# Taking the products that only occupy the tensor engine out of a GRU, attention and expert kernel

## The chip, the cores and the metric

One Trainium2 chip, all 8 cores (two dies: cores 0 to 3 and 4 to 7). Time is the device time of the slowest core in microseconds. The cores do not talk to each other: each computes its own stripe of the output from its own inputs.

## The reference, cut to what matters

```python
def reference(x, cond, ...):                       # x: (2, 1024, 256), fp32
    # 1. a GRU over the 1024 steps of each sequence, hidden state 256
    #    gi = sigmoid([x, h] @ W + W_b); r, u = gi[:, :H], gi[:, H:]
    #    c = tanh([x, r*h] @ U + U_b);   h = u*h + (1-u)*c
    # 2. causal attention over the GRU's states: 16 query heads, 4 key/value heads,
    #    64 per head, a slope per head times (query - key), softmax, Wo
    x = x + attention(gru(x, cond, W, W_b, U, U_b), Wq, Wk, Wv, Wo, angle, log_slopes)
    # 3. v + a, with a = v through a wavelet and a gate per column: a scale of each column
    f = cond2(x, cond, ...)
    # 4. 8 experts of rank 64, the best 2 by a softmax of their logits
    logits = f @ Wg.T + bg
    return x + sum over the best 2 of gate * (gelu(f @ W1[e].T) @ W2[e].T) * 2
```

## The kernel before, in words

Four cores share one sequence: each runs the whole GRU over its 1024 steps (the GRU is repeated on the four), and then takes every fourth row (256 rows) through attention, the residual and the experts. Everything is written out by hand as one program per engine with semaphores; there is no scheduler, so the order in the code is the order on each engine.

**GRU phase** (`gru_phase`, tensor engine program `run_pe` at L1161). The sequence is cut into 64 chunks of 16 steps, all chunks side by side in the columns. Three rough passes over half chunks find each chunk's start (`fine_pass`, to about 88 us), `evaluate` (L1366) takes all gates at the path found, and two linear passes (`linear_pass`, L1413 ff.; `off` is the deviation from the path) run 16 steps each in a serial chain. One step goes from `off_c` of VectorE to the tensor engine (`add_off`, L1411, four products at L1223), to ScalarE (`off`, L746) and VectorE (`off_rh` L1024, `off_r` L1026, `off_u` L1027, `off_z` L1029, `off_c` L1031) with products between them. A step issues 24 products of 64 columns, four of 128 columns, and in three of four steps one of 256 columns of the next quad. Then VectorE compares both passes and the tensor engine adds the comparison up over the partitions (`check`, L1464, product at L1467). `until_settled` (L386) reads the verdict on every engine and branches over a slow repeat pass that these inputs don't need.

**Attention phase** (`attention_phase`, tensor engine program `run_pe`, L1903). Products with `select` (L2039) pick the core's own rows; `side` (L1906) projects keys, queries and values; `maximum` (L1940) computes scores only for the row maxima, which VectorE reduces (L1780); `row` (L1953) turns the maxima into a row of the queries. 48 tiles follow: `score` (L1963), two exponentials on ScalarE (L1712, L1713), the fp16 remainder on GpSimd (L1653), `use` (L1981) three tiles later. After them come `outputs` (Wo, L1998), `mixture` (router logits and first expert weights, L2010), the router on VectorE (L1858 to L1888), the turn of the weights (L2072), their spread over the hidden columns (L2079), and last the second expert weights (L2092): 24 products for each half of the rows, then VectorE adds the residual (L1900) and SyncE stores.

**The products in question.** Each phase has a helper:

```python
def keep_warm(count, bank=...):
    for _ in range(count):
        MM(bank[0:HD, 0:GROUPS * HD], v_hi[:, 0, 0, HD:2 * HD], v_hi[:, 0, :, HD:2 * HD], start=True, stop=True)
```

It multiplies a 128x64 piece of `v_hi` with 256 columns of it into a PSUM bank whose content nobody reads at that time. It has no semaphore, in or out, and no data depend on it. (`add_zeros`, L1253, six products of zeros in the first rough pass, has a like purpose and stays.) It is L1166 in the GRU phase and L2034 in the attention phase. The calls: 10 products ahead of each of the two linear passes (L1419), 8 ahead of and 8 behind the verdict's product (L1479, L1481), 8 on either side of the first `row` (L2046, L2048), 12 behind `mixture` while the router runs (L2069), 4 behind the turn (L2075), and 11 ahead of the last products (L2084). Their sum is 36 in the GRU phase and 43 in the attention phase.

Of the kernel before, what the change touches and what calls it, by code (L numbers as in the profile page):

```python
# [48 lines left out]
HEADS, GROUPS, HD = 16, 4, 64  # L49
# [109 lines left out]
def gru_phase(nc, ctx, sems, ins, kept):  # L159
# [14 lines left out]
    start = sb("start", wide)  # L174
# [75 lines left out]
    banks = [ctx.enter_context(nc.psum_tensor(f"gru_bank{i}", [P, 512], F32)) for i in range(8)]  # L250
# [910 lines left out]
    def run_pe(pe):  # L1161
        MM = nc.tensor.matmul
        def keep_warm(count, bank=banks[0]):

            for _ in range(count):
                MM(bank[0:HD, 0:GROUPS * HD], kept.v_hi[:, 0, 0, HD:2 * HD], kept.v_hi[:, 0, :, HD:2 * HD], start=True, stop=True)  # L1166

# [245 lines left out]
        def linear_pass(number):  # L1413
# [4 lines left out]

            keep_warm(10, r_bank[1])  # L1419
            if number == 0:  # L1420
# [57 lines left out]
        linear_pass(1)  # L1478
        keep_warm(8)  # L1479
        check()  # L1480
        keep_warm(8)  # L1481
        until_settled(pe, "pe", last_pass)

# [3 lines left out]
def attention_phase(nc, ctx, sems, out, kept):  # L1487
# [415 lines left out]
    def run_pe(pe):  # L1903
# [126 lines left out]

        def keep_warm(count, bank=s_bank[1]):

            for _ in range(count):
                MM(bank[0:HD, 0:GROUPS * HD], v_hi[:, 0, 0, HD:2 * HD], v_hi[:, 0, :, HD:2 * HD], start=True, stop=True)  # L2034

# [9 lines left out]
        take(before_tiles[:-1])  # L2045
        keep_warm(8)  # L2046
        take(before_tiles[-1:])
        keep_warm(8)  # L2048

# [18 lines left out]

        keep_warm(12, y_bank[1])  # L2069
        pe.wait_ge(weight_split, 1)  # L2070
# [3 lines left out]
        mm.then_inc(weight_turned, 1)  # L2074
        keep_warm(4, y_bank[1])  # L2075
        pe.wait_ge(weightT_set, 1)
# [5 lines left out]
        for q in range(QB):  # L2082
            if q == 0:
                keep_warm(11, y_bank[1])  # L2084
            products = ((kept.w2T_hi, mixed_hi), (kept.w2T_lo, mixed_hi), (kept.w2T_hi, mixed_lo))
            pe.wait_ge(mixed_hi_set, q + 1)
            for i, (w, mix) in enumerate(products):
                if mix is mixed_lo:
                    pe.wait_ge(mixed_split, q + 1)
                for k in range(KT):  # L2090
                    for m in range(MT):
                        mm = MM(by_tile(out_bank[q], KT)[:, k, :], w[:, m, P * k:P * (k + 1)], mix[:, q, m, :],  # L2092
                                start=(i == 0 and k == 0 and m == 0), stop=True, skip_group_check=True)
            mm.then_inc(out_sums, 1)
# [71 lines left out]
```

## Time and profile before

| | |
|---|---|
| runs of the kernel before | 287.88 us median of 3 (287.35 to 288.48) |
| the profiled execution | 287.26 us, span of its slowest core (core 3) 285.4 us |
| spans of the 8 cores | 282.4 to 285.4 us |
| mean granted clock of the 8 cores | 0.958 to 0.976 |
| busy on core 3 | PE 233.9 us (82%), DVE 207.6 (73%), ACT 172.2 (60%), POOL 113.0 (40%) |
| products on PE | 2475 |

The span runs from a core's first to its last instruction; 1.9 us of the execution's own time lie around it. PE is the tensor engine (PEld its weight loads), DVE VectorE, ACT ScalarE, POOL GpSimd, SP SyncE. The granted clock is a share of full speed: 1.00 is 2.4 GHz and 0.50 is 1.2 GHz, and no stretch of the trace shows another level. A product's record holds its latency, so back-to-back products overlap in the records: the spacing of starts is what a product costs in a stream. "[idle before <-X]" is the time that the engine stood idle before a row and what ended it.

### The profile page before, as it was taken

The page shows a single profiled execution, that of the slowest core. Times are in us where ns is not written, and L with a number is a line of the kernel's source. Part 1 is how long each engine was busy: PE and PEld are TensorE (multiplying, and loading weights), DVE is VectorE, ACT ScalarE, POOL GpSimd, SP SyncE. Part 2 cuts the span into 40 slices and gives each one's busy share as a digit, 9 for nine tenths or more (in the row PEclk, how much of TensorE's full clock was granted, in tenths as well). Part 3 has the DMA queues.
Part 4 walks back from the last instruction along what each step waited for, and adds up shares of the span by engine and source line. Part 5 has one row for each costly group of instructions (what it writes and reads, how often), then busy time and mean ns, then how long its engine had stood idle before and what let it go on. Part 6 is the DMA issues. An engine that isn't in the chain of part 4 may idle for free. (4 is left out here: it accounts for less than half of the span.)

```text
span 285.4 us, 6494 instructions; the slowest of 8 cores (282.4 to 285.4 us)
## 1 busy us (share of the span) xinstructions
PE 233.9 (82%) x2475; PEld 157.3 (55%) x2475; DVE 207.6 (73%) x556; ACT 172.2 (60%) x411; POOL 113.0 (40%) x190
## 2 busy tenths in 40 slices
PE   0288798998999999898989829699769969978886
PEld 0036565665657877677777624445335434533775
DVE  3277766777888999967767723984996986864664
ACT  2736565675776676445379523457857956879431
POOL 3374302211000004755455600134675996869100
PEclk9999999999999999999999998968997995999999
DMA  6789200000000000000000000000000000000001
GB/s 127 221 229 306 64 2 0 3 0 2 1 2 0 3 0 2 3 2 2 2 2 2 3 6 6 0 0 2 0 0 0 3 0 0 2 0 2 2 2 38
DMA packets 7643, 7.47 MB, mean 26 GB/s; under 512 B 2358, under 2 KB 6134, under 8 KB 7606
## 3 DMA queue, kind: packets, MB, share of 16 engines
q1 hardware_dynamic: 6768, 6.20, 8.0%
q10 hardware_dynamic: 838, 0.79, 0.8%
q8 instruction: 22, 0.36, 0.5%
q14 instruction: 15, 0.12, 0.2%
HBM read 6.73 MB, written 0.26 MB: 24 GB/s over the span
## 5 line engine op out<-in xcount | busy, mean ns | idle before, releaser
L1653 POOL TENSOR_TENSOR probs_lo<-probs,probs_hi 128x512 f16<-128x512 f32 (+3 forms) x48 | 43.9, 923 | 43.7 <-ACT probs_hi L1713 40.4
L1780 DVE TENSOR_REDUCE peak<-att_bank 128x1 f32<-128x512 f32 (+3 forms) x48 | 25.4, 546 | 11.4 <-PE att_bank L1950 10.1
L1712 ACT ACTIVATE probs<-att_bank 128x512 f32<-128x512 f32 (+3 forms) x48 | 23.7, 494 | 15.3 <-PE att_bank L1977 9.4
L1713 ACT ACTIVATE probs_hi<-att_bank 128x512 f16<-128x512 f32 (+3 forms) x48 | 23.6, 492 | 0.0
L1947 PE MATMUL att_bank<-k_a,q_a 67*128 67x512 f16 (+3 forms) x48 | 16.8, 361 | 8.0 <-DVE peak L1780 7.5
L746 ACT ACTIVATE off<-gru_bank 128x128 f16<-128x128 f32 x32 | 8.9, 278 | 22.6 <-PE gru_bank L1411 19.6
L1807 DVE RECIPROCAL share<-prob_sums 128x128 f32<-128x128 f32 x16 | 14.7, 937 | 6.0 <-ACT prob_sums L1695 5.9
L1974 PE MATMUL att_bank<-q_a,k_a 97*128 97x512 f16 (+3 forms) x48 | 17.3, 361 | 1.9 <-ACT q_a L1685 1.2
L1175 PE MATMUL gru_bank<-xT_hi,w_hi 128*128 128x512 f16 x24 | 8.1, 490 | 12.5 <-ACT w_hi L588 12.5
L1247 PE MATMUL gru_bank<-fine_t,w_hi 128*128 128x128 f16 x168 | 13.0, 220 | 6.3 <-DVE fine_t L948 1.9
L1024 DVE SCALAR_TENSOR_TENSOR off_rh<-gru_bank,by_r 128x128 f16<-128x128 f32 x32 | 9.3, 290 | 11.8 <-PE gru_bank L1223 11.8
L1995 PE MATMUL att_bank<-probs_hi,v_hi 128*128 128x512 f16 (+3 forms) x48 | 16.7, 347 | 0.8 <-POOL probs_lo L1653 0.8
L1975 PE MATMUL att_bank<-q_b,k_b 128*128 128x512 f16 (+3 forms) x48 | 17.1, 357 | 0.0
L1995 PE MATMUL att_bank<-probs_lo,v_hi 128*128 128x512 f16 (+3 forms) x48 | 16.7, 349 | 0.0
L1995 PE MATMUL att_bank<-probs_hi,v_lo 128*128 128x512 f16 (+3 forms) x48 | 16.6, 347 | 0.0
L550 POOL MEMSET miss_sq<- 128x256 f32 x1 | 0.3, 316 | 40.7 <-DVE off_r L1026 40.7
L1247 PEld LDWEIGHTS gru_bank<-fine_t,w_hi 128*128 128x128 f16 x168 | 9.4, 98 | 10.0 <-DVE fine_t L948 3.1
L1239 PE MATMUL gru_bank<-xp_hi,ident 128*128 128x256 f16 x72 | 14.5, 272 | 0.1
L1223 PE MATMUL gru_bank<-off,w_hi 128*128 128x64 f16 x128 | 9.3, 195 | 5.7 <-ACT off L746 3.1
L1947 PEld LDWEIGHTS att_bank<-k_a,q_a 67*128 67x128 f16 x48 | 4.9, 103 | 15.1 <-DVE peak L1780 10.5
L1247 PE MATMUL gru_bank<-fine_uh,w_hi 128*128 128x128 f16 x160 | 12.2, 219 | 0.0
L1247 PEld LDWEIGHTS gru_bank<-fine_rh,w_hi 128*128 128x128 f16 x92 | 5.2, 98 | 12.0 <-DVE fine_rh L889 4.7
(347 smaller groups left out, 791.5 us busy)
## 6 DMA issues: line engine op xcount, KB each, us to landing
xT<-in_xT SPq DMA_DIRECT2D x2, 512.0 KB, 7.6
wo_raw<-in_woT SPq DMA_DIRECT2D x2, 512.0 KB, 8.7
w_raw<-in_W ACTq DMA_DIRECT2D x1, 512.0 KB, 8.9
w_raw<-in_W SPq DMA_DIRECT2D x1, 512.0 KB, 5.2
wq_raw<-in_wqT SPq DMA_DIRECT2D x1, 512.0 KB, 8.3
w_raw<-in_w1T SPq DMA_DIRECT2D x1, 512.0 KB, 7.9
w_raw<-in_w2T SPq DMA_DIRECT2D x1, 512.0 KB, 10.0
w_raw<-in_U ACTq DMA_DIRECT2D x1, 256.0 KB, 9.2
```

The source lines that it names most:

```text
L1024: V.scalar_tensor_tensor(out=off_rh[:, :, :], in0=sums(r_bank, l), scalar=-1 / WSCALE, in1=by_r[:, :, l, :], op0=ALU.mult, op1=ALU.mult).t ...
L1239: yield MM(bank[n % 2][:, 256 * m:256 * (m + 1)].rearrange("p (s a j) -> p s a j", s=2, a=HALVES), kept.ident16[:, :], xp_hi[:, KT * g + m ...
L1247: mm = MM(dst[:, m, :], w_hi[:, KT + k, g * D + m * P:g * D + (m + 1) * P], of(k), start=False, stop=True, skip_group_check=True)
L1653: G.tensor_tensor(tile_view(probs_lo[r], t), tile_view(probs[r], t), tile_view(probs_hi[r], t), ALU.subtract).then_inc(probs_split, 1)
L1712: A(tile_view(probs[r], t), tile, ACT.Exp, scale=SCORE_SCALE)
L1713: A(tile_view(probs_hi[r], t), tile, ACT.Exp, scale=SCORE_SCALE).then_inc(probs_set, 1)
L1780: V.tensor_reduce(peak[:, c, g, qb:qb + 1], m_bank[turns.index(("max", i)) % 2][:, 0:max_width(i)], AX.X, ALU.max).then_inc(peak_done, 1)
L1807: V.reciprocal(share[half][:, step, :], prob_sums[half][:, step, :]).then_inc(share_set, 1)
L1947: mm = MM(dst[:, 0:width], q_a[0:67, g, qb, :, :].rearrange("p h i -> p (h i)"), k_a[0:67, g, HALF_T * c:HALF_T * c + width], start=True, ...
L1974: MM(dst, k_a[0:97, g, keys], q_a[0:97, g, queries, :, :].rearrange("p b h i -> p (b h i)"), start=True, stop=False)
L1975: mm = MM(dst, k_b[:, g, keys], q_b[:, g, queries, :, :].rearrange("p b h i -> p (b h i)"), start=False, stop=True)
L1995: mm = MM(dst, v[:, kb, g, :], tile_view(p[r], t), start=(kb == 0 and i == 0), stop=True, skip_group_check=True)
```

## The change

All calls of `keep_warm` and both helpers are taken out. Nothing else is moved: no semaphore, buffer, transfer or other engine's program is touched.

```diff
--- before.py
+++ after.py
@@ -1160,10 +1160,6 @@
 
     def run_pe(pe):
         MM = nc.tensor.matmul
-        def keep_warm(count, bank=banks[0]):
-
-            for _ in range(count):
-                MM(bank[0:HD, 0:GROUPS * HD], kept.v_hi[:, 0, 0, HD:2 * HD], kept.v_hi[:, 0, :, HD:2 * HD], start=True, stop=True)
 
 
         pe.wait_ge(warm_set, 1)
@@ -1416,7 +1412,6 @@
             for _ in rest_products(0):
                 pass
 
-            keep_warm(10, r_bank[1])
             if number == 0:
                 pe.wait_ge(rest_set, QUADS - 1)
             pe.wait_ge(off_start_set, number + 1)
@@ -1476,9 +1471,7 @@
         evaluate()
         linear_pass(0)
         linear_pass(1)
-        keep_warm(8)
         check()
-        keep_warm(8)
         until_settled(pe, "pe", last_pass)
 
     return Programs(run_sync, run_pool, run_act, run_dve, run_pe)
@@ -2028,10 +2021,6 @@
             for op, i in ops:
                 (maximum if op == "max" else row)(i)
 
-        def keep_warm(count, bank=s_bank[1]):
-
-            for _ in range(count):
-                MM(bank[0:HD, 0:GROUPS * HD], v_hi[:, 0, 0, HD:2 * HD], v_hi[:, 0, :, HD:2 * HD], start=True, stop=True)
 
 
         for h, hist in enumerate((hist_hi, hist_lo)):
@@ -2043,9 +2032,7 @@
         for j in range(AHEAD):
             side(j)
         take(before_tiles[:-1])
-        keep_warm(8)
         take(before_tiles[-1:])
-        keep_warm(8)
 
         side(AHEAD)
         for t in range(len(tiles)):
@@ -2066,13 +2053,11 @@
         for q in range(QB):
             mixture(q)
 
-        keep_warm(12, y_bank[1])
         pe.wait_ge(weight_split, 1)
         for q in range(QB):
             mm = MM(turn_bank[0:LOW_ROW + EXPERTS, P * q:P * (q + 1)], weight_split16[:, q, 0:LOW_ROW + EXPERTS], ident16[:, :],
                     start=q == 0, stop=True, skip_group_check=True)
         mm.then_inc(weight_turned, 1)
-        keep_warm(4, y_bank[1])
         pe.wait_ge(weightT_set, 1)
         for q in range(QB):
             for m in range(MT):
@@ -2080,8 +2065,6 @@
                         weightT[0:LOW_ROW + EXPERTS, P * q:P * (q + 1)], start=m == 0, stop=True, skip_group_check=True)
             mm.then_inc(weight_sums, 1)
         for q in range(QB):
-            if q == 0:
-                keep_warm(11, y_bank[1])
             products = ((kept.w2T_hi, mixed_hi), (kept.w2T_lo, mixed_hi), (kept.w2T_hi, mixed_lo))
             pe.wait_ge(mixed_hi_set, q + 1)
             for i, (w, mix) in enumerate(products):
```

## Rows read from the trace of the kernel before

**Rows 1.** Spans of two cores, with mean granted clock.

```profile
core 0: 284.9 us, clock 0.958
...
core 4: 282.4 us, clock 0.976
```

**Rows 2.** The page: the chain that ended last, and the granted clock in 40 slices.

```profile
PEclk9999999999999999999999998968997995999999
...
DVE 17%; PE 16%; issue 3%; ACT 3%; POOL 1%; POOLq 0%
```

**Rows 3.** Stretches of core 3: length, busy time (count) per engine, granted clock, DMA.

```profile
167.20:171.40 4.20, 0.00 (x0) 0.00 (x0) 0.11 (x1) 1.49 (x2) 0.00 (x0) 0.91 0.04 10
183.60:185.60 2.00, 0.02 (x1) 0.00 (x0) 1.94 (x5) 1.30 (x3) 1.04 (x1) 1.00 0.00 0
204.00:206.00 2.00, 0.04 (x1) 0.00 (x0) 1.94 (x4) 1.95 (x5) 1.53 (x4) 1.00 0.00 0
```

**Rows 4.** All keep-busy products of both phases: count, ns shortest/median/longest, first and last start.

```profile
L1166 PE MATMUL gru_bank<-v_hi x36: 272/273/297, 107.9 to 166.8; 128*64 128x256 f16 x36
...
L2034 PE MATMUL att_bank<-v_hi x43: 272/273/297, 179.4 to 279.6; 128*64 128x256 f16 x43
```

**Rows 5.** Timeline of core 3, start of the first linear pass: start, us, instruction [idle before].

```profile
107.93 1.28 PE L1166 MATMUL gru_bank<-v_hi 128*64 128x256 f16 x10
...
109.14 0.23 PE L1424 MATMUL gru_bank<-rest_up,ident 128*128 128x128 f16 x1
...
109.59 0.29 DVE L1024 SCALAR_TENSOR_TENSOR off_rh<-gru_bank,by_r 128x128 f16<-128x128 f32 x1
```

**Rows 6.** Timeline of core 3, start of the second linear pass.

```profile
136.54 1.28 PE L1166 MATMUL gru_bank<-v_hi 128*64 128x256 f16 x10
...
137.14 0.29 DVE L1053 TENSOR_TENSOR rest_up<-rest_up,move 128x128 f16<-128x128 f16 x1
...
137.75 0.23 PE L1424 MATMUL gru_bank<-rest_up,ident 128*128 128x128 f16 x1
```

**Rows 7.** Timeline of core 3, engine PE: 256-column products back to back at half clock.

```profile
193.86 0.42 PE L1929 MATMUL att_bank<-wkv_hi,hist_hi 128*128 128x256 f16 x1
194.07 0.42 PE L1929 MATMUL att_bank<-wkv_lo,hist_hi 128*128 128x256 f16 x1
```

**Rows 8.** Timeline of core 3 around the verdict.

```profile
164.01 1.06 PE L1166 MATMUL gru_bank<-v_hi 128*64 128x256 f16 x8
...
166.04 1.06 PE L1166 MATMUL gru_bank<-v_hi 128*64 128x256 f16 x8
...
171.41 1.89 PE L2039 MATMUL att_bank<-hist_hi,select 128*128 128x256 f16 x4 [4.30 <-issue]
```

**Rows 9.** Timeline of core 3, first scores.

```profile
180.84 1.06 PE L2034 MATMUL att_bank<-v_hi 128*64 128x256 f16 x8
...
181.97 0.28 PE L1929 MATMUL att_bank<-wkv_hi,hist_hi 128*128 128x256 f16 x1
...
185.63 0.39 PE L1947 MATMUL att_bank<-k_a,q_a 67*128 67x512 f16 x1 [2.01 <-DVE peak L1780]
```

**Rows 10.** Attention phase of core 0, then of core 4; columns as in Rows 3.

```profile
171.03:284.86 113.83, 95.68 (x709) 56.47 (x709) 81.74 (x174) 70.17 (x158) 57.54 (x71) 0.90 0.01 4
...
171.65:282.39 110.74, 92.02 (x709) 55.08 (x709) 81.21 (x174) 70.01 (x158) 57.42 (x71) 0.94 0.01 4
```

**Rows 11.** Timeline of core 3, the router and the last products.

```profile
275.38 1.50 PE L2034 MATMUL att_bank<-v_hi 128*64 128x256 f16 x12
...
277.16 0.29 PE L2072 MATMUL att_bank<-ident,weight_split 128*40 128x128 f16 x2 [0.28 <-DVE weight_split L1888]
...
278.47 1.39 PE L2034 MATMUL att_bank<-v_hi 128*64 128x256 f16 x11
...
279.83 0.62 PE L2092 MATMUL att_bank<-mixed_hi,w2T_hi 128*128 128x128 f16 x8
...
282.08 0.61 PE L2092 MATMUL att_bank<-mixed_lo,w2T_hi 128*128 128x128 f16 x8
```

## The prediction

> **What bounds the kernel now.** I read the page first: its chain of waits gives 17% to VectorE and 16% to PE and little to anyone else, so the work passes from engine to engine and no engine is a plain bound; its line of the granted clock has full tenths except in five of the slices behind the verdict, at about 171 us and later [rows 2]. Next I compared the cores, since all run the same program with its own luck in the clock: core 0 with a mean clock of 0.958 needs 284.9 us, core 4 with 0.976 needs 282.4 [rows 1]. From the first product of attention on it is 113.83 us against 110.74, with the same 709 products [rows 10]. The clock is the only thing that differs, so the loss can be priced: core 0 lacks 284.9 x 0.042 = 12.0 us of clock, which is 23.9 us at half; core 4 lacks 6.8, 13.6 us at half. 10.3 us more at half cost 3.1 us, **0.30 us per us at half** where PE shares the path with others.
>
> Then the stretches without products. PE was idle for 4.2 us behind the verdict and the clock fell in there, from 1.00 to a mean of 0.91 [rows 3]. It was idle for 2.0 us from 183.6 and again from 204.0, at full clock in both [rows 3]; behind the first the slice from 185.5 to 192.6 us stands at 6 tenths, behind the second the digits stay at 9 [rows 2]. So an idle stretch of 2 us among thin work can take the clock down and need not. A 256-column product costs 0.11 us at full clock (12 of them in 1.50 us, the last one's latency of 0.27 in it [rows 4, 11]) and 0.21 at half [rows 7].
>
> **The change part by part.** It removes 36 + 43 = 79 products of 0.11 us [rows 4], 8.7 us of PE's time, with their 79 weight loads. It adds nothing, no wait either. What a removed product gives back is the time for which something already released stood behind it; what it costs is clock.
>
> *First linear pass.* Ten products run from 107.93, and the pass's first product starts at 109.14 [rows 5]. It could start 1.2 us sooner. But VectorE reaches its first operation of the pass, L1024, at 109.59 with no idle time ahead of it [rows 5]: it comes straight from `by_r` and `aim`, which don't need PE. So the gain is 0, between 0 and 1.2. PE idles for about 1.2 us instead, after dense work, then thin products. Dense work on one side makes a fall unlikely on one core, but the slowest of eight counts: I take 0.3 us, about half of the price of a fall as worked out next.
>
> *Second linear pass.* Ten products from 136.54 with 1.28 us; VectorE's corrected start is done at 137.14 + 0.29 = 137.43, PE takes it at 137.75 [rows 6]. With 0.05 us for the hand-over it is 137.49: **0.26 us gained**, surely. The pass then takes (164.01 - 137.75) / 16 = 1.64 us a step [rows 6, 8]. A step streams 24 x 64 + 4 x 128 + 256 = 2304 columns, 0.96 us at 2.4 GHz and 1.92 at 1.2. At half clock a step thus can't take less than 1.92 and takes some 2.05 with its hand-overs, 0.4 us more. Here thin steps lie on both sides of 1 us of idleness, so a fall is likely. I take that half clock lasts two steps, 0.8 us, at odds of 4 in 5: 0.65. Net +0.4 us; ends -0.26 and +2.
>
> *Verdict.* The eight before end before the verdict's product is due; of the eight behind it the last ends at 166.04 + 1.06 = 167.1, and PE's next product comes 4.30 us later, waiting for nothing that the profile shows [rows 8]. The four others have branched meanwhile, so this restart is PE's own; the clock falls in it in spite of the products. I take 0. If PE's branch starts only when they are through, up to 0.5 us is gained; if the clock falls sooner and attention's first products start at half on cores where they don't now, up to 0.8 is lost (3 us at 0.30).
>
> *First scores.* The second eight start at 180.84 and end at 181.9; the next product starts at 181.97, released by VectorE, not by them [rows 9]: no gain. Without the sixteen, PE does some 1 us of products in the 4 us before that, and then meets the idle 2.01 us ahead of 185.63 [rows 9], the one behind which the clock falls today [rows 2, 3]. I expect the fall ahead of 182. Six products of 256 columns and the first score (512 + 512 + 128) then cost 6 x 0.11 + 2 x 0.21 + 0.05 = 1.1 us more, which the 2.01 us idle swallow: PE waits there for VectorE's maxima. Behind 185.63 the code's order has 512, 2 x 384 + 128, 256 + 128 and 2 x 256 + 128 columns, 2432 in all, 1.0 us more at half with no cover, since VectorE takes the maxima as they come. Add 0.3 for a chance of one in three that the clock also stays down for some 3 us longer (0.9 at 0.30). **+1.3 us**; ends 0.2 and 2.1 (7 us at 0.30).
>
> *Router and last products.* Each of the three groups ends before what follows is released: `weight_split` at 277.16 has its own 0.28 us wait behind the twelve, and the last 48 products start at 279.83, once ScalarE has `mixed_hi` [rows 11]. No gain. Without the 27, PE has ten short products between 275.4 and 279.8, less than 0.6 us of streaming in 4.4 us, like the idleness behind the verdict, in which the clock did fall [rows 3, 8]. Here nothing hides PE: the last 48 products stand between `mixed_hi` and the store. They are spaced (282.08 - 279.83) / 40 = 0.056 us at 128 columns [rows 11]; at 1.2 GHz 128 columns take 0.107. All at half: 48 x 0.051 = 2.4 us, and 0.3 for the turn and the spread. If the clock falls only shortly before or comes back before the end, a third of it is saved. I take **+2.3 us**; ends 1.2 and 2.7. One rule here speaks for less. The Trainium skill (TensorE: Matmul & The Clock Gate, Back-to-back issue gap) puts a stream of weight load and 128-column product at about 81 ns each at full clock. By that half clock would add 26 ns and not 51, an estimate of 1.2 us for this stage. The rows have 56 ns with weight loads between, so the 2.4 stands.
>
> Sum: 0.3 + 0.4 + 0 + 1.3 + 2.3 = **4.3 us**. Against the profiled execution's own 287.26 (span 285.4 and 1.9 around it) that is 291.6; the median shown is 0.6 above that execution, so I say **292.2 us**.
>
> **Rivals.** *Little of it shows* (0.17). A fall comes late or ends soon, as behind 204.0 us [rows 3]: the last products lose 1.2, the first scores 0.2 to 0.5, the passes nothing: 289.6. Against it stand the 4.4 us at the router. A page takes this side: the Trainium skill (TensorE: Matmul & The Clock Gate, What's actually happening) says the penalty of getting up to speed is under 1% of a typical kernel's span, at most 2.9 us here by that estimate. [rows 1, 10] show more than that between two cores with the same work, so I give it no more.
>
> *No change* (0.08): the removed products were too light to hold the clock, or the idle stretches too short to lose it; then only 0.26 us is left, 287.6.
>
> *Faster* (0.04): the removed products were a queue ahead of real ones. PE works in order; if at the first pass the first product, and not VectorE's queue, sets the start, 1.2 us come back, with 0.26 at the second and 0.5 at the verdict's branch: 2.0 us, 285.9. It decides if L1024 moves ahead of 109.3 while the clock line keeps its nines. For it: the 1.2 us are there [rows 5]. Against it: VectorE has no idle time there, and it needs the clock to hold in all five places.
>
> *Worse* (0.09): in a linear pass the clock falls and stays down, because the thin steps never bring it back. One whole pass at half is 16 x 0.4 = 6.4 us: 298. Against it: stretches at half last a few us in the rows, then full clock returns, and a step at half has PE streaming nearly all the time.
>
> **How the numbers follow.** The forecast has 0.62. Range: 289.2 (the cheap case nearly whole) to 295.4 (high ends of scores and router and a second fall in a pass, 7.5 us); outside lie the no-change, the faster and the worst case and a little more. A measurement of this kernel tells about 0.5% from no change, 286.4 to 289.3. Faster is the one rival, 0.04; same is no change and the lowest edge of the cheap case, 0.09; slower 0.87.
>
> **What would show it.** No L1166 and L2034 rows; the last 48 products at about 0.107 us spacing over most of their length; half clock from about 181 us on and not from 187; the second pass's first product 0.05 us behind `rest_up`, then steps of 2 us at half clock; the first pass's L1024 where it was. Wrong: the clock line full at the router, or L1024 sooner by 1 us, or a linear pass longer than 28 us.

## The result, and the profile after

The changed kernel takes **291.38 us** (median of four runs, 290.46 to 292.54), the kernel before 288.15 (287.35 to 288.48) in the same session: a ratio of 1.0123, with a 95% interval of 1.0096 to 1.0150. The profiled execution has 291.73 us and a span of 289.9. The forecast was 292.2 in a range of 289.2 to 295.4. Medians here and below are over all executions, while ratios and intervals leave out the slow ones, in which one die lagged at a lower clock.

First the cores' spans and clocks, to be laid beside [rows 1]:

```profile
core 0: 288.5 us, clock 0.923
core 1: 289.9 us, clock 0.929
...
core 4: 286.6 us, clock 0.946
...
core 6: 284.2 us, clock 0.958
```

Seven of the eight cores have lost clock, and the best one, core 6, stands at 0.958, where it and the worst of the others stood before. Then the two lines of the page that answer to [rows 2]:

```profile
PEclk9997999999999999999799977669987995999997
...
PE 16%; DVE 16%; ACT 4%; issue 4%; POOL 1%; POOLq 0%; DVEq 0%
```

The first 7 has nothing to do with the change: it is a stretch of core 1 at half clock at 23.4 us, in the rough pass, where no product was removed. One core has the like at 22 us in a kernel below that keeps all 79 products (`one_port_fill`). Core 1 starts its first linear pass at 110.9 us, the others at 108.8 to 109.8. The next 7, alone among nines, is the second linear pass; 7, 7, 6, 6 are the verdict and the first scores, where the same slices of [rows 2] have 9, 8, 9, 6; the 7, 9, 9, 5 in the later tiles stood there before; and the last digit, a 7 for a 9, is the router.

**The linear passes.** The timeline of core 4, start of the first pass, a core on which the clock held (against [rows 5]):

```profile
107.87 0.22 PE L1419 MATMUL gru_bank<-rest_up,ident 128*128 128x128 f16 x1
...
109.14 0.26 ACT L746 ACTIVATE off<-gru_bank 128x128 f16<-128x128 f32 x1
...
109.59 0.28 DVE L1024 SCALAR_TENSOR_TENSOR off_rh<-gru_bank,by_r 128x128 f16<-128x128 f32 x1
```

PE starts the pass 1.3 us before ScalarE takes its result, and VectorE reaches L1024 0.80 us behind L1013, the instruction ahead of it; in the kernel before it is 0.84 on the same core. Nothing was gained, because nothing had waited for the ten products. The second pass, on core 1 (against [rows 6]):

```profile
138.92 0.29 DVE L1053 TENSOR_TENSOR rest_up<-rest_up,move 128x128 f16<-128x128 f16 x1
...
139.27 0.23 PE L1419 MATMUL gru_bank<-rest_up,ident 128*128 128x128 f16 x1 [0.88 <-DVE rest_up L1053]
```

Here PE stands idle for 0.88 us and starts 0.06 us behind the value that it waits for. In [rows 6] it was 0.32 behind it: 0.26 us is gained. Stretches of the same view as [rows 3] show the price on the cores where the clock fell, core 1 in the second pass:

```profile
139.50:142.80 3.30, 3.22 (x47) 2.54 (x43) 2.39 (x10) 1.76 (x5) 1.37 (x4) 0.50 0.00 0
```

The granted clock is 0.50 of full speed, the lower of the two levels, and PE is busy for 3.22 of 3.30 us with 47 products, where core 4 at full clock is busy for 3.01 us with 64 in the same window. Core 3 has the like from 111.9 to 115.2 in the first pass. It happened on three of the eight cores in each pass, once, for 3.4 us, and then full clock came back.

**The verdict and the first scores**, core 1:

```profile
170.20:177.00 6.80, 3.55 (x9) 1.99 (x10) 0.11 (x1) 1.23 (x2) 0.00 (x0) 0.50 0.04 10
177.20:183.60 6.40, 4.29 (x30) 2.08 (x28) 5.18 (x12) 4.54 (x8) 0.00 (x0) 1.00 0.00 0
184.00:194.00 10.00, 9.07 (x40) 4.87 (x40) 8.38 (x17) 3.59 (x8) 2.73 (x3) 0.50 0.01 2
```

The clock falls at 170.2, is back at 177.0 and falls again at 183.8, for 10.2 us. The second fall begins at 181.7 to 184.2 us on seven cores and at 187.3 on core 4; in the kernel before it began at 186.5 to 189.3, and the two falls lasted 3.4 to 6.8 us each.

**The router and the last products**, core 1, first the stretch and then the timeline (against [rows 11]):

```profile
282.90:286.20 3.30, 3.30 (x35) 3.30 (x32) 1.48 (x3) 0.33 (x1) 0.00 (x0) 0.50 0.01 2
```

```profile
280.01 0.29 PE L2058 MATMUL att_bank<-ident,weight_split 128*40 128x128 f16 x2 [1.71 <-DVE weight_split L1881]
...
282.69 0.94 PE L2075 MATMUL att_bank<-mixed_hi,w2T_hi 128*128 128x128 f16 x8 [1.30 <-ACT mixed_hi L1740]
283.43 1.06 PE L2075 MATMUL att_bank<-mixed_hi,w2T_lo 128*128 128x128 f16 x8
284.28 1.06 PE L2075 MATMUL att_bank<-mixed_lo,w2T_hi 128*128 128x128 f16 x8
...
286.56 0.61 PE L2075 MATMUL att_bank<-mixed_lo,w2T_hi 128*128 128x128 f16 x8
```

PE is idle for 1.71 and 1.30 us ahead of the turn and of the last products. These are spaced (284.28 - 283.43) / 8 = 0.106 us, at half clock, and 0.06 in the last group, with full clock again. In [rows 11] all were spaced 0.056. The 48 take 4.5 us and not 2.9, on the path to the store.

**Stage by stage.** The ends of the stages are the starts of the same instructions in each core's trace: the first, 16th, 17th and 32nd L746 (`off`, the steps of the two passes), attention's first product (L2039, after: L2028), the ninth and the 48th exponential of the tiles (L1712), the logits (L1858) and the end of the last product. Each number is the mean of the eight cores of the profiled execution, in us; line numbers aside, all kernels of this study are read this way:

```
                   first  to the  second  to first  to 9th  9th to  to the  to last
                   pass   second  pass    product   tile    48th    logits  product
before             25.31   3.37   24.41    8.92     30.17   59.82   11.34    8.56
changed            25.89   3.11   24.71    8.74     30.60   60.40   11.35   10.39
no_router          25.31   3.37   24.42    9.04     29.94   59.13   11.34   10.27
no_linear          25.58   3.12   24.56    8.61     29.83   59.37   11.34    8.56
no_verdict         25.32   3.37   24.41    9.18     30.39   59.59   11.35    8.56
no_scores          25.32   3.37   24.41    9.01     30.44   59.92   11.34    8.56
thin               25.57   3.12   24.57    9.08     30.57   59.11   11.34   10.29
router_back        26.01   3.12   24.75    8.62     30.65   59.78   11.34    8.56
fill_only          25.31   3.37   24.43    8.78     28.78   62.45   11.34    8.56
better             25.31   3.12   24.45    9.19     29.13   62.41   11.34    8.56
one_port           25.31   3.37   24.41    9.24     30.54   54.57   11.34    8.56
one_port_fill      25.30   3.37   24.41    8.72     28.89   55.47   11.34    8.56
one_port_best      25.31   3.11   24.44    8.74     29.10   55.47   11.34    8.56
one_port_changed   25.80   3.12   24.65    8.55     30.47   54.84   11.35   10.15
```

Changed less before: +0.58, -0.26, +0.30, -0.18, +0.43, +0.58, 0 and +1.83, in sum 3.3 us. **More than half of the loss is the router's.** Of the +0.58 in the first pass 0.26 is no loss: its first step begins 0.26 us sooner, as PE no longer holds it up, while the next ones stay where VectorE puts them. Without it the stages lose 3.0 us.

### The profile page after: what moved, and what is told of

Read it like the earlier page. It is cut to its first block and busy times, and to the rows that moved or that the text cites. A ratio compares the mean times of both kernels' runs of the same rounds, so it can differ in the third digit from the quotient of the medians.

```text
span 289.9 us, 6336 instructions; the slowest of 8 cores (284.2 to 289.9 us)
## 1 busy us (share of the span) xinstructions
PE 229.8 (79%) x2396; PEld 154.6 (53%) x2396; DVE 208.4 (72%) x556; ACT 172.1 (59%) x411; POOL 112.8 (39%) x190
## 5 line engine op out<-in xcount | busy, mean ns | idle before, releaser
L1773 DVE TENSOR_REDUCE peak<-att_bank 128x1 f32<-128x512 f32 (+3 forms) x48 | 25.6, 547 | 11.5 <-PE att_bank L1943 10.1
L1940 PE MATMUL att_bank<-k_a,q_a 67*128 67x512 f16 (+3 forms) x48 | 18.0, 391 | 6.1 <-DVE peak L1773 5.6
L746 ACT ACTIVATE off<-gru_bank 128x128 f16<-128x128 f32 x32 | 8.9, 277 | 23.0 <-PE gru_bank L1407 20.5
L1967 PE MATMUL att_bank<-q_a,k_a 97*128 97x512 f16 (+3 forms) x48 | 17.9, 373 | 2.7 <-ACT q_a L1678 2.0
L1024 DVE SCALAR_TENSOR_TENSOR off_rh<-gru_bank,by_r 128x128 f16<-128x128 f32 x32 | 9.3, 290 | 11.8 <-PE gru_bank L1219 11.7
L1219 PEld LDWEIGHTS gru_bank<-off,w_hi 128*128 128x128 f16 x128 | 5.6, 99 | 12.2 <-ACT off L746 12.2
```

The source lines that it names most:

```text
L1219: mm = MM(dst[:, m, :], w[:, KT + k, g * D + m * P:g * D + (m + 1) * P], of[:, k, :], start=(fresh and m == k == 0), stop=True, skip_group ...
L1773: V.tensor_reduce(peak[:, c, g, qb:qb + 1], m_bank[turns.index(("max", i)) % 2][:, 0:max_width(i)], AX.X, ALU.max).then_inc(peak_done, 1)
L1940: mm = MM(dst[:, 0:width], q_a[0:67, g, qb, :, :].rearrange("p h i -> p (h i)"), k_a[0:67, g, HALF_T * c:HALF_T * c + width], start=True, ...
L1967: MM(dst, k_a[0:97, g, keys], q_a[0:97, g, queries, :, :].rearrange("p b h i -> p (b h i)"), start=True, stop=False)
```

## The experiments

Twelve kernels were run, each side by side with the kernel before. The first four take one part of the change out at a time.

**The router's 27 products removed, all others kept.**

```
-        keep_warm(12, y_bank[1])
         pe.wait_ge(weight_split, 1)
...
-        keep_warm(4, y_bank[1])
         pe.wait_ge(weightT_set, 1)
...
-            if q == 0:
-                keep_warm(11, y_bank[1])
```

> Only the 27 products around the router are taken out; the other 52 stay. Clock theory: the clock falls between the first expert weights and the last 48 products on every core, and these 48 run at 0.107 us spacing for most of their length. From the logits' first operation on VectorE to the core's end, 11.3 us before become 12.9 to 13.8 as in the changed kernel; the time goes up by 1.6 to 2.4 us, ratio 1.006 to 1.008, half or more of the whole loss. Rival (the loss of the whole change is made in the long phases ahead, and the end is hidden by VectorE and the store): within 0.5 us of the kernel before.

Measured: 289.12 us, ratio 1.0066 (1.0042 to 1.0089). All eight cores end the last product 1.6 to 2.3 us later, and the stages ahead of it stay within 0.4 us of the range that the cores of the kernel before have. Core 5, the first and the last group of the last products:

```profile
279.84 0.95 PE L2088 MATMUL att_bank<-mixed_hi,w2T_hi 128*128 128x128 f16 x8 [1.30 <-ACT mixed_hi L1747]
...
283.71 0.61 PE L2088 MATMUL att_bank<-mixed_lo,w2T_hi 128*128 128x128 f16 x8
```

The last group starts 3.87 us behind the first; in [rows 11] it was 2.25. The difference of 1.62 us is the whole of the loss on this core, 32 of the 48 products at 0.05 us more. This part is settled: it is on the path, it costs on every core, and by the ratios (0.66 of 1.23%) it is about half of what the change costs.

**The linear passes' twice ten products removed.**

```
-            keep_warm(10, r_bank[1])
             if number == 0:
```

> Only the ten products ahead of each linear pass are taken out. Clock theory: the second pass starts 0.26 us sooner; in most cores the clock falls near the start of the second pass and in some near the start of the first, and each fall costs 0.6 to 1.1 us in that pass. Slowest core 0.3 to 1.2 us later, ratio 1.001 to 1.004. Rival (products only stood in the way): 0.26 us or more faster, ratio 0.999 or less, and no half clock between 100 and 165 us.

Measured: 287.97 us, ratio 1.0031 (1.0006 to 1.0057). In its profiled execution seven of the eight cores keep full clock through both passes; there the second pass starts 0.26 us sooner and nothing is lost. Core 3 is the eighth:

```profile
139.80:143.20 3.40, 3.40 (x53) 3.02 (x52) 2.16 (x9) 1.46 (x4) 1.78 (x4) 0.50 0.00 0
```

Its second pass takes 25.3 us and not 24.4, 0.85 more, and it is the execution's slowest core, 285.2 us; but core 4, which had no such fall, needs 285.0. All executions have the span of every core: over the twelve of this kernel the mean core takes 283.5 us and the slowest 286.0, against 283.8 and 285.5 in the kernel before. So the mean core loses nothing and the slowest, which sets the time, loses some 0.5 us. That the slowest cores are those with a fall in a pass is argued from the profiled executions; the others have no trace.

**The verdict's sixteen removed.**

```
-        keep_warm(8)
         check()
-        keep_warm(8)
```

> Only the sixteen products around the verdict are taken out. Clock theory: nothing is lost, since the clock falls in PE's restart with and without them; the restart from the end of the second pass to the first product of attention gets up to 0.3 us shorter. Ratio 0.998 to 1.001. Rival (they shorten the half clock at the start of attention): first probabilities 0.8 us later after the first product, ratio 1.003.

Measured: 287.44 us, ratio 1.0008 (0.9981 to 1.0035). The half clock begins at 165.5 to 168 us and not at 169 to 172, which costs nothing by itself, since PE has nothing to do until attention's first products. One thing in this trace was not foreseen. On three of the eight cores (1, 5 and 6) these products start 9.9 to 10.3 us behind the second pass and not 8.4 to 8.9. PE on core 6, then on core 2:

```profile
173.13 1.89 PE L2037 MATMUL att_bank<-hist_hi,select 128*128 128x256 f16 x4 [6.67 <-issue]
```

```profile
171.31 1.89 PE L2037 MATMUL att_bank<-hist_hi,select 128*128 128x256 f16 x4 [4.98 <-issue]
```

The changed kernel has no such core, `better` below has two. What makes the restart longer there is open.

**The first scores' sixteen removed.**

```
         take(before_tiles[:-1])
-        keep_warm(8)
         take(before_tiles[-1:])
-        keep_warm(8)
```

> Only the sixteen products at the first scores are taken out. As predicted: clock falls at 181 to 184 us instead of 186 to 189 and 1.3 us are lost. As the changed kernel's trace reads: the fall comes sooner but full clock comes back no later, so that from the first product of attention to the ninth tile the slowest cores need about 30.6 us as before and the time stays within 0.5 us; only cores that had the short stretch at half before lose 1 us.

Measured: 288.36 us, ratio 1.0031 (0.9999 to 1.0062), which just holds no change. On seven of the eight cores the clock does what was forecast and falls at 180.7 to 183.6 us; on core 2 it falls at 186.9, as before. The same 10.2 us of core 0 in this kernel and in the kernel before:

```profile
180.70:190.90 10.20, 8.45 (x35) 4.49 (x36) 9.05 (x18) 3.69 (x8) 2.73 (x3) 0.50 0.00 0
```

```profile
180.70:190.90 10.20, 7.82 (x47) 4.48 (x46) 9.26 (x19) 3.69 (x8) 2.73 (x3) 0.82 0.00 0
```

All of it at half clock, where before it was 0.82 in the mean. VectorE was busy for 9.05 and for 9.26 of the 10.2 us, which speaks for PE having little of the path there. From attention's first product to the ninth tile the eight cores take 30.0 to 31.0 us; before, three took 29.4 and five 30.3 to 30.8. So no core is as fast there as three were, and the last ones, which set the time, are within 0.3 us of where they were. Part of the loss is given back: cores with 3.4 us at half behind the verdict reach the third exponential 17.4 to 17.7 us behind attention's first product, where four cores before had 16.4, but the ninth at 30.0 to 30.3 where three of those four had 29.4 and one 30.3: full clock returns no later than before.

The four ratios exceed 1 by 0.66, 0.31, 0.08 and 0.31%, 1.36% in sum, against 1.23% for the whole change: by the slowest core the parts add up within their intervals. By the mean of the eight cores they don't. By the spans of the executions that the ratios count, the four parts cost the mean core 1.5, -0.3, 0.1 and 0.4 us, 1.7 in sum, and the whole change takes it from 283.8 (284.2 in the profiled execution) to 287.7. So some of what the eight cores lose together is in none of the four, and where is open.

**All 79 products kept, with 8 moving columns and not 256.**

```
-                MM(bank[0:HD, 0:GROUPS * HD], v_hi[:, 0, 0, HD:2 * HD], v_hi[:, 0, :, HD:2 * HD], start=True, stop=True)
+                MM(bank[0:HD, 0:8], v_hi[:, 0, 0, HD:2 * HD], v_hi[:, 0, 0, HD:HD + 8], start=True, stop=True)
```

and the same in the helper of the first phase.

> The kernel before with all its 79 keep-busy products kept where they are, but each with 8 moving columns instead of 256, so that the tensor engine issues and fetches as many instructions, in the same order and into the same banks, and streams almost nothing in them. If the loss is the clock (my theory), this kernel loses what the changed one lost: a ratio of 1.008 to 1.015 to the kernel before, with the half clock from about 166 us on at the verdict, from about 182 on at the first scores and from about 277 to 282 at the router. If the loss has to do with the instructions themselves (their place in the queue, what is fetched behind them), it loses nothing: 0.997 to 1.003, with the half clock where it was before.

Measured: 290.05 us, ratio 1.0102 (1.0076 to 1.0127). All instructions are there, by the view of one line with its count and durations, and the clock falls all the same. The two lines and the page's clock:

```profile
L1166 PE MATMUL gru_bank<-v_hi x36: 172/173/216, 109.3 to 167.6; 128*64 128x8 f16 x36
```

```profile
L2034 PE MATMUL att_bank<-v_hi x43: 169/173/213, 180.9 to 280.1; 128*64 128x8 f16 x43
```

```profile
PEclk9997999999999999999999957659897997999987
```

Its row in the table is near that of the changed kernel, but for the passes, where no core fell in the first and one in the second, and for the later tiles; its mean core takes 285.7 us, between the kernel before and the changed one. So the loss of the time is not in the presence, the order or the fetching of instructions: with 256 columns each they keep the fall at the router off on all eight cores, with 8 on none.

**The changed kernel with the router's 27 put back.**

```
+        keep_warm(12, y_bank[1])
         pe.wait_ge(weight_split, 1)
...
+        keep_warm(4, y_bank[1])
         pe.wait_ge(weightT_set, 1)
...
+            if q == 0:
+                keep_warm(11, y_bank[1])
```

> The changed kernel with the router's 12, 4 and 11 products put back, the other 52 left out. Theory (the parts add up, and the router's are the only ones worth more than half a microsecond): 0.7% of the time comes back, so a ratio of 1.003 to 1.008 to the kernel before, and 11.3 to 11.4 us from the logits to the end with no half clock there. Rival (the parts depend on each other: what is lost upstream, by lateness or by a shifted clock, brings the fall at the router back): 1.009 or more.

Measured: 289.28 us, ratio 1.0063 (1.0039 to 1.0087). The last stage is 8.56 us on all cores again. What is lost upstream does not bring the fall at the router; and in the kernel without the 27 it came with nothing lost upstream.

**More keep-busy products, in the tiles.** If 0.30 us per us at half clock is right, then holding the clock where it still falls in the kernel before should pay.

```
+        FILL = {0: (2, 14), 10: (0, 14), 14: ("row", 9), 26: ("row", 12), 38: ("row", 8)}
...
             score(t)
-            take(beside[t])
+            fill(t)     # the same, with the products ahead of the named step, into s_bank[(t + 1) % 2]
```

> The kernel before with all its 79 products and 57 more of the same kind, in five gaps of the tensor engine in the attention tiles: 14 at tile 0 between its second and its third maximum, 14 at tile 10, 9 at tile 14, 12 at tile 26 and 8 at tile 38, each ahead of a product that waits there for the vector engine. Theory (the stretches at half clock cost about 0.3 us for each us wherever the engine has work, and there are six to ten such us left in the attention): the half clock at 187 to 192 us goes and the time falls by 1 to 3 us, ratio 0.990 to 0.996. Rival (the tiles wait for the exponentials, and the clock there costs nothing): 0.998 to 1.002 with the half clock gone. Second rival (the products delay the row and the maximum behind them): over 1.002.

Measured: 288.41 us, ratio 1.0050 (1.0029 to 1.0070), slower. The clock was held:

```profile
PEclk9999999999999999999999997999988999799999
```

The ninth tile comes 1.4 us sooner, as it should, and then 2.6 us are lost up to the 48th. Two rows of the timeline say where. At tile 14, core 3, the clock falls just then, and my nine products take 2.13 us:

```profile
212.71 2.13 PE L2049 MATMUL att_bank<-v_hi 128*64 128x256 f16 x9
...
212.97 0.17 DVE L1789 TENSOR_SCALAR peak<-peak_late 128x4 f16<-128x4 f32 x1
...
214.76 0.58 PE L1959 MATMUL att_bank<-ident,peak 128*1 128x128 f16 x4
```

The row's products behind them had their operand at 213.14 and start at 214.76, 1.6 us late. That is my second rival. On cores 2 and 5, where the clock did not fall there, the tiles behind the ninth take 61.4 us, on the others 62.7 to 62.9. And further on, core 4:

```profile
237.38 3.38 POOL L1653 TENSOR_TENSOR probs_lo<-probs,probs_hi 128x512 f16<-128x512 f32 x3
...
238.11 2.67 DVE L1789 TENSOR_SCALAR peak<-peak 128x4 f16<-128x4 f32 x1
...
241.94 0.39 PE L1947 MATMUL att_bank<-k_a,q_a 67*128 67x512 f16 x1 [1.82 <-DVE peak L1780]
```

VectorE's L1789 has four columns to scale and takes 2.67 us. It ends at 240.78, just behind the last of three instructions of GpSimd's that run back to back up to 240.76, and PE then waits 1.82 us for the maximum queued behind it. It takes 2.68 us at this place on all eight cores. The same instruction in the kernel before, on core 4 and then on core 0:

```profile
237.58 3.41 POOL L1653 TENSOR_TENSOR probs_lo<-probs,probs_hi 128x512 f16<-128x512 f32 x3 [0.50 <-ACT probs_hi L1713]
...
238.63 0.17 DVE L1789 TENSOR_SCALAR peak<-peak 128x4 f16<-128x4 f32 x1
```

```profile
240.11 1.15 POOL L1653 TENSOR_TENSOR probs_lo<-probs,probs_hi 128x512 f16<-128x512 f32 x1 [1.09 <-PE att_bank L1995]
240.21 1.08 DVE L1789 TENSOR_SCALAR peak<-peak 128x4 f16<-128x4 f32 x1
```

On core 0 it starts 0.10 us behind the start of a GpSimd instruction and ends 0.03 us behind that one's end. On core 4 GpSimd runs three in a row too, but L1789 starts about 0.1 us ahead of the end of the first (3.41 / 3 = 1.14 us each) and is through at once. So the length goes by where in GpSimd's work it starts, which is a cause that I had not seen. Why it waited for one instruction on core 0 and for three in the kernel with the 57 products is not shown: elsewhere it waited for one only, though another followed at once (0.84 us at 251.10 on core 0 of the kernel before). This instruction also differs between cores 0 and 4 of [rows 1, 10], from which I had priced the clock.

**The same with the change's parts that had seemed harmless**, 7 products ahead of the second pass and none at the verdict.

```
-            keep_warm(10, r_bank[1])
+            keep_warm(7 if number else 10, r_bank[1])
...
-        keep_warm(8)
         check()
-        keep_warm(8)
```

> As the kernel with the 57 products more, and two of the change's edits taken over where they were worth something or nothing: the second linear pass has 7 keep-busy products instead of 10 (so that they end before the values they stand ahead of, a gain of 0.26 us in the changed kernel), and the verdict's 16 are left out (nothing in the run without them). Theory: 0.2 to 0.3 us less than the kernel with the 57 products more, so a ratio of 0.989 to 0.996 to the kernel before. Rival: 7 products don't hold the clock in the second pass, and some cores lose 0.6 us there: no better than the kernel with the 57 products more.

Measured: 288.84 us, ratio 1.0063 (1.0042 to 1.0083): no better than the kernel with the 57 alone. The seven products do what they should (to the second pass it is 3.12 us on all cores, with full clock in it), but 0.26 us is less than what the tiles add or take. And leaving out the verdict's sixteen may not be harmless. In its profiled execution, on cores 0 and 2 attention's first products come 10.3 and 10.1 us behind the second pass, on the others 8.6 to 9.4, and these two are its slowest cores (287.8 and 287.2 us, the others 283.9 to 286.1).

**VectorE's two small steps replaced.** The Trainium skill (SBUF — State Buffer, Who interferes with whom) names a mechanism that fits the rows: VectorE and GpSimd share one pair of ports that one of them holds for a whole instruction; a `tensor_scalar` in its fast mode and an instruction with two SBUF inputs need it, a `tensor_reduce` does not. So the scaling and the joining of maxima become one reduction, and the factor moves to ScalarE, which copies the row in any case.

```
-            if half:
-                V.tensor_tensor(peak_late[:, g, :], peak[:, 0, g, blocks], peak[:, 1, g, blocks], ALU.max).then_inc(peak_joined, 1)
-                dve.wait_ge(peak_joined, g + 1)
-            V.tensor_scalar(peak16[:, g, blocks], peak_late[:, g, :] if half else peak[:, 0, g, blocks], -1 / PEAK_SCALE, None, ALU.mult
-                            ).then_inc(peak_set, 1)
+            V.tensor_reduce(peak16[:, g, blocks], peak[:, 0:half + 1, g, blocks].rearrange("p c b -> p b c"), AX.X, ALU.max).then_inc(peak_set, 1)
...
-              m_bank[turns.index(("row", i)) % 2][0:1, :], ACT.Copy).then_inc(row_set, 1)
+              m_bank[turns.index(("row", i)) % 2][0:1, :], ACT.Copy, scale=-1 / PEAK_SCALE).then_inc(row_set, 1)
```

> The kernel before, all its keep-busy products kept, with VectorE's two small steps on the maxima (TENSOR_TENSOR L1787 and TENSOR_SCALAR L1789, 4 columns each) replaced by one TENSOR_REDUCE that writes the fp16 maxima unscaled; the factor -1/32 moves into ScalarE's copy of the row. Theory (the TENSOR_SCALAR lasts 0.17, 0.60, 0.93, 1.08 or 2.68 us, as long as GpSimd's run of products that it falls into, and a reduction doesn't wait for GpSimd): every one of the eight lasts 0.16 to 0.25 us, the third and sixth included; the cores whose seventh lasted 1.08 us reach the logits 1 to 2.5 us sooner, ratio 0.990 to 0.996. Rival (the length is the vector engine's own, or the wait moves to the next of its instructions): 0.998 to 1.002.

Measured: **282.32 us, ratio 0.9827** (0.9801 to 0.9854), with every keep-busy product of the kernel before. The new instruction by count and ns (shortest, median, longest), and the page's busy times and clock:

```profile
L1786 DVE TENSOR_REDUCE peak<-peak x8: 156/159/162, 181.5 to 247.3; 128x4 f16<-128x4 f32 x4, 128x4 f16<-128x8 f32 x4
```

```profile
PE 231.0 (82%) x2475; PEld 156.6 (56%) x2475; DVE 202.7 (72%) x552; ACT 171.8 (61%) x411; POOL 114.0 (41%) x190
...
PEclk9999999999999999999999996886997999999999
```

All eight last 0.16 us, while GpSimd does the same work as before; so far that rule of the Trainium skill and the trace agree. The twelve instructions that they replace took 5.8 to 6.8 us on the eight cores, the eight take 1.3. From the ninth tile to the 48th the cores take 54.2 to 55.1 us, and no longer 58.6 to 61.1. The theory was right in kind and too small in size, 1.7% against the 0.4 to 1.0 expected: I had counted one instruction of the twelve. Part of the gain can be that there are four instructions and four hand-overs less, and that less of the tiles runs at half clock; this kernel doesn't tell these from the port.

The clock also stays up behind 217 us, without a product more. And here its price can be read with all of VectorE's small steps alike. From the ninth tile to the 48th, cores 0, 1, 4 and 6 have one stretch at half clock and take 54.9 to 55.1 us, the four others have none and take 54.2. Cores 1 and 2, the same 3.42 us:

```profile
213.82:217.24 3.42, 3.21 (x17) 1.78 (x18) 1.64 (x4) 2.33 (x7) 1.50 (x3) 0.50 0.00 0
```

```profile
213.82:217.24 3.42, 2.66 (x24) 1.44 (x23) 2.02 (x5) 2.54 (x8) 1.55 (x3) 1.00 0.00 0
```

0.8 us for 3.4 us at half is 0.23 us per us in this place. The kernel with the 57 products gives 0.25 at most ahead of the ninth tile: 1.4 us for the whole second fall, 5.5 us on the mean core.

**That replacement with the 57 products more, and with 7 products ahead of the second pass.** The edits are the ones above.

> The kernel with the 57 products more in the tiles, with the same replacement of the two small steps on VectorE. Theory (the clock in the attention is worth 2 to 3 us, as the 33rd tile's start shows in the kernel with the 57 products, and the one VectorE instruction of 2.68 us at 238 us took it all back): 3 to 4 us faster than with the 57 products alone, a ratio of 0.985 to 0.992 to the kernel before, and under that of the replacement alone by 0.003 or more. Rival (the tiles behind it are bound by GpSimd and VectorE anyway): no more than 0.002 under that of the replacement alone.

Measured: 281.61 us, ratio 0.9808 (0.9782 to 0.9833).

> As the kernel with the 57 products more and the replacement, and with 7 keep-busy products instead of 10 ahead of the second linear pass, so that they end before its values are there. Theory: 0.26 us less than without that, ratio 0.984 to 0.991. Rival (7 don't hold the clock in every execution): the same or up to 0.3 us more.

Measured: 281.57 us, ratio 0.9810 (0.9780 to 0.9840).

With the port out of the way the 57 products are no loss any more (ratio 1.005 alone, and 0.998 here, as 0.9808 / 0.9827), but what they bring, 0.2%, is within the intervals: 1.6 us gained up to the ninth tile, 0.9 lost after it, perhaps in part by the nine products at tile 14, which I didn't take out again. The seven products can't be told from ten. So the clock in the tiles was worth little here, where it was down for some 10 us only, and the replacement is the version to keep.

**The replacement in the changed kernel.**

> The changed kernel, without any keep-busy product, with the replacement of VectorE's two small steps by one reduction. Theory (the two effects are independent: the change's loss is the clock at the router, 0.7%, and 0.3 to 0.5% spread over the first tiles and the linear passes): as much over the replacement alone as the changed kernel is over the kernel before, 1.0 to 1.4%, so a ratio to the kernel before of 0.993 to 0.997. Rival (part of what the first scores lost was VectorE's instructions falling into other runs of GpSimd's, not the clock): 0.7 to 0.9% over the replacement alone, a ratio of 0.989 to 0.992.

Measured: 285.72 us, ratio 0.9961 (0.9936 to 0.9986), which is 0.9961 / 0.9827 = 1.0136 over the replacement alone, within some 0.4% by both intervals (an estimate). Of the difference 0.4 us, or 0.14%, lie outside the slowest core's span. So the change costs about as much with the small steps replaced as without: two effects that are independent within the intervals, and the loss of the change is not one of the port. The rival's 0.7 to 0.9% lies at the edge of that.

## Why the prediction was right, and where it was off

The time fell into the range, and the mechanism held: products that nothing waits for were the reason why the clock stayed up where real work came next. The sum was too large. It forecast 4.3 us over a median of 287.88, and measured were 3.2 us over 288.15; that the two times are only 0.8 us apart is in part the luck of a kernel before that took 0.3 us more when it was timed beside the changed one. Term by term, in the prediction's order:

- *Price of the clock, 0.30 us per us at half.* A little high: 0.23 in one place where the runs show it, 0.25 at most in the other. It was read from a pair of cores that differed in more than the clock. The sentence "the clock is the only thing that differs" was wrong; I had compared products alone and not VectorE's instructions one by one. L1789 at 240 us is 0.91 us longer on core 0, and the pair of steps at 214 us is 0.94 us longer on core 4, so that the twelve take 5.8 us on either. How much of the 3.1 us between the two cores is theirs is therefore open.
- *First linear pass, +0.3.* The gain is 0, with L1024 at 109.59 as said. The clock fell on three of eight cores, 0.8 to 0.9 us each, so +0.32 on the mean core. That a fall is unlikely on one core was right, and so was the sum: each fall cost a little more than the 0.65 to 0.8 of the prediction and came on fewer cores than the half that it had been multiplied by.
- *Second linear pass, -0.26 and +0.65.* The gain is -0.26 on every core. The fall came on three of eight cores and not at odds of 4 in 5, at 0.55 to 0.8 us: +0.30 on the mean core. This term was too large, by its odds and not by its price.
- *Verdict, 0.* Right: 1.0008 alone, and -0.18 us in the changed kernel, within the 0.5 that PE's branch could give back. The clock falls 2.4 to 4.3 us sooner on six of the eight cores, under the idle stretch. That PE's restart would be longer on five of the sixteen cores of the two kernels that leave these products out and keep the linear passes' ten was not foreseen, and its cause is open.
- *First scores, +1.3.* The fall came at 181.7 to 184.2 us on seven cores, against 186.5 to 189.3: right, if a little late. Its cost was mis-sized: +0.43 us up to the ninth tile on the mean core, since no core is at 29.4 any more, and about 0 for the last cores (30.4 to 31.0 us, before up to 30.8). The term at fault is the 1.0 us of 2432 columns "with no cover". By the kernel without the sixteen some 1.0 to 1.3 us are indeed lost up to the third exponential on cores with the short fall behind the verdict, 0.6 on the others; but VectorE was busy for nine tenths of that stretch at either clock, and full clock is back no later than before, so that 0.7 to 0.9 and 0.3 us are left at the ninth tile. What follows in the tiles, +0.58 in the changed kernel and +0.10 in the kernel without the sixteen, differs by up to 3.8 us between cores of one execution, which differ in VectorE's small steps as well as in the clock, and I can't split it further.
- *Router and last products, +2.3.* Measured +1.63 us on six cores and +2.45 on two, where half clock lasted 6.8 us and not 3.4 (279.1 to 285.9 on core 3) and all 48 ran in it. Right in kind, and the spacing of 0.106 us is the 0.107 forecast. On the six it was mis-sized by taking all 48 at half: full clock returned while some 16 of them were still to come. The low end, "a third of it is saved", was the better number. The Trainium skill's 81 ns (TensorE: Matmul & The Clock Gate, Back-to-back issue gap), by which it would have been 1.2 us, is not what happened: the spacing went from 0.056 to 0.106.

The measured terms on the mean core make 3.0 us, the prediction 4.3. The router accounts for 0.5 of the difference, the second pass for 0.35 and the verdict's stage for 0.2. The scores and the tiles behind them account for 0.3: +1.0 together where 1.3 was said, and they come that near by luck, through what the later tiles lost.

The rivals: "no change" and "faster" fell, as the clock line went down at the second pass, the first scores and the router, and the time by over 0.5% to the slow side. "Worse" fell too, since no pass was at half clock for more than 3.4 us. "Little shows", 289.6, was near in two of its terms, the scores and the second pass. The other rule of the Trainium skill that took its side (TensorE: Matmul & The Clock Gate, What's actually happening, under 1% of a span) is neither borne out nor refuted here: what is lost is 1.23%, with an interval of 0.96 to 1.50%.

## What to carry to other kernels

Look for keep-busy work where PE has been idle and a dense run of products then stands between the last input and the store: there it was worth most (27 products of 0.11 us saved 1.6 to 2.5 us on every core). Where another engine was busy for nine tenths of the stretch, sixteen of the same products held the clock for longer and bought 0.31%, with an interval that reaches 0. And before pricing one cause from two cores or two stretches, compare all engines' instructions in them by their durations: an instruction of four columns lasted 0.17 us on one core and 1.08 on another, and replacing its kind was worth 1.7%, more than all 79 keep-busy products.

## What the runs showed of the hardware that I had not expected

- A VectorE `TENSOR_SCALAR` of 128x4 lasted anything from 0.17 to 2.68 us (0.60, 0.84, 0.93 and 1.08 were frequent). The longest lasted to the end not of the one GpSimd instruction that was running but of three in a row (3.38 us). A `TENSOR_REDUCE` to the same four columns lasted 0.16 us each time.
- Faster PE work upstream can cost time downstream: with the clock held in the kernel with the 57 products, L1789 came to start in the first of three GpSimd instructions in a row, and its 2.68 us took back a good part of what they had gained.
- With 79 products of 8 columns the clock fell at the router on all eight cores, as with none; with 79 of 256 columns it fell there on none. PE's busy time on the page was 232.9, 229.8 and 233.9 us, in this order.
- PE's restart behind the verdict, in which it waits for nothing that the profile shows, took 5.0 us on one core and 6.7 on another in one execution of the same program.
- In a linear pass the clock fell for 3.4 us at a time and came back by itself in the thin steps, which kept PE busy for 3.2 of 3.3 and 3.4 of 3.4 us at half clock.
